# Attention and a quantised feed-forward layer: x + bo made during attention, an inner dimension padded to 768, and another order of the work on three engines

### What is the reference?

```python
# x: (4, 2048, 256); 16 heads of 16; scores get a bias linear in the distance
x = layernorm(x + attention(x) @ Wo + bo)         # attention as usual, softmax in fp32
def fp4_quant_dequant(x):                         # blocks of 16 along the last dim
    scale = max(max(abs(xb)) / 6, 1e-12)
    xn = xb / scale
    return grid[searchsorted(mid, abs(xn))] * sign(xn) * scale
def fp4_linear(x, w): return fp4_quant_dequant(x) @ fp4_quant_dequant(w).T
gate, up = fp4_linear(x, w_gate), fp4_linear(x, w_up)     # 256 -> 704
ffn = fp4_linear(silu(gate) * up, w_down)                 # 704 -> 256
out = layernorm(x + ffn)
```

### What was edited?

- A DRAM buffer for x + bo is added. During attention, once a step, SyncE loads 128 rows of x, GpSimd adds bo to them, and SyncE stores them; the FFN block loads this buffer instead of x, and its own addition on GpSimd (`xb`) and its load of bo are gone.
- The last piece of the inner dimension is padded from 64 to 128: zeros in `hq` and in the rows of `down`. The last transpose and the last matmul of the down projection are as large as the others, and ScalarE copies the second half of `hqT` with one instruction of 384 columns in place of two (256 and 64x128).
- `h_small` and its scale have two buffers.
- GpSimd: the second layernorm's variance, mean and power go ahead of `xq`, with only `nbias` between `xq` and `hq`; the first layernorm's `var_eps` of the next tile stands at the end of a body.
- ScalarE: `c` of h, then `c` of x, go ahead of the copies to `hqT`.
- VectorE: h's scale and inverse go ahead of `z`; the statistics of `z` and the addition that makes `y` go ahead of x's inverse; `add_c` and `take_from_c` of h stand ahead of those of x.

```diff
+            @block.gpsimd
+            def _(pool):
+                nc.gpsimd.memset(keep["down"][F % P:P, F // P, :], 0.0).then_inc(pad_set, 1)
+                pool.wait_ge(pad_set, 1)
 
...
+                def load_x(step):
+                    if step >= 2:
...
+                def store_x(step):
+                    sp.wait_ge(xs_added, step + 1)
...
                         if not (first and i == 0):
                             store_ctx(*((it, 0) if j else (it - 1, 1)))
+                            store_x(4 * u + i - 1)
...
                         if not (last and i == 3):
+                            load_x(4 * u + i + 1)
                             store_max(*after(it, j))
...
+                def add_bo(it, j):
+
+                    pool.wait_ge(xs_loaded[j], 16 * it + 16)
+                    nc.gpsimd.tensor_tensor(xs[j][:], xs[j][:], bo[:], ALU.add).then_inc(xs_added, 1)
+
...
                         copy(it, j)
                         normalise(2 * it + j - 2, False)
+                        add_bo(it - (1 - j), 1 - j)
                         split_max(2 * it + j)
...
-        small2, big2, c2 = (sb(n, [P, F]) for n in ("h_small", "h_big", "h_c"))
+        small2, sc2 = sb("h_small", [P, 2, F]), sb("h_scale", [P, 2, NB2])
+        big2, c2 = (sb(n, [P, F]) for n in ("h_big", "h_c"))
         am1, sc1, rs1 = (sb(n, [P, NB1]) for n in ("x_amax", "x_scale", "x_inverse"))
-        am2, sc2, rs2 = (sb(n, [P, NB2]) for n in ("h_amax", "h_scale", "h_inverse"))
-        xq, hq = sb("xq", [P, E]), sb("hq", [P, F])
+        am2, rs2 = (sb(n, [P, NB2]) for n in ("h_amax", "h_inverse"))
+        xq, hq = sb("xq", [P, E]), sb("hq", [P, HT * P])
...
-                    sp.dma_start(xn[:, j2, :], io["x"][bass.ds(n * P, P), :]).then_inc(in_loaded[j2], 16)
+                    sp.dma_start(xn[:, j2, :], scratch["xb"][bass.ds(n * P, P), :]).then_inc(in_loaded[j2], 16)
...
                 load((0, 0, 0))
-                sp.dma_start(bo[:], io["bo"].partition_broadcast(P)).then_inc(const["bo"], 16)
...
-                        sp.wait_ge(s["wo_mm"], here[0] + 1)
-                        sp.wait_ge(s["xb_done"], here[0] + 1)
+                        sp.wait_ge(s["y1"], here[0] + 1)
                         load(ahead)
...
+                nc.gpsimd.memset(hq[:, F:HT * P], 0.0).then_inc(mset, 1)
+                def var_eps(i, n):
 
                     pool.wait_ge(s[f"ag{i + 1}"], n + 1)
                     nc.gpsimd.tensor_tensor(ve[i][:], mv[i][:, 1:2], eps[:], ALU.add).then_inc(s[f"ve{i + 1}"], 1)
+
+                def rsqrt(i, n):
+
                     pool.wait_ge(s[f"ve{i + 1}"], n + 1)
                     nc.gpsimd.tensor_tensor(rstd[i][:], ve[i][:], mhalf[:], ALU.pow).then_inc(s[f"rstd{i + 1}"], 1)
...
                 def body(v, j):
-                    if t := tile(v, j, 0):
-                        rsqrt(0, t[0])
-                    if t := tile(v, j, -2):
-
-                        n = t[0]
+                    ahead, here, gate, done = tile(v, j, 1), tile(v, j, 0), tile(v, j, -2), tile(v, j, -4)
+                    if here:
+                        rsqrt(0, here[0])
+                    if gate:
+
+                        n, _, j2 = gate
                         pool.wait_ge(s_q2[2], n + 1)
                         nc.gpsimd.tensor_tensor(rs2t[:], rs2[:], tie[:], ALU.mult).then_inc(s["rs2_tie"], 1)
                         pool.wait_ge(s["rs2_tie"], n + 1)
+                        if positive(n - 1):
+                            pool.wait_ge(s_q2[4], n - 1)
+                        scale(small2[:, j2 % 2], h[:], rs2t[:], NB2).then_inc(s_q2[3], 1)
+                    if done:
+
+                        m = done[0]
+                        var_eps(1, m)
+                        if positive(m):
+                            pool.wait_ge(s["out_done"], m)
+                        nc.gpsimd.tensor_tensor(nmean[:], mv[1][:, 0:1], mone[:], ALU.mult).then_inc(s["nmean2"], 1)
+                        rsqrt(1, m)
+                    if here:
+                        n = here[0]
+                        pool.wait_ge(s_q1[6], n + 1)
                         if positive(n):
-                            pool.wait_ge(s_q2[4], n)
-                        scale(small2, h, rs2t, NB2).then_inc(s_q2[3], 1)
-                    if t := tile(v, j, 1):
-                        n, v2, j2 = t
-                        pool.wait_ge(in_loaded[j2], 32 * (v2 + 1))
+                            pool.wait_ge(s["x_tr"], n)
+                        scale(xq[:], small1[:], sc1[:], NB1).then_inc(s["xq_done"], 1)
+                    if done:
+                        pool.wait_ge(s["nmean2"], m + 1)
+                        pool.wait_ge(s["rstd2"], m + 1)
+                        nc.gpsimd.tensor_tensor(nbias[:], nmean[:], rstd[1][:], ALU.mult).then_inc(s["nbias2"], 1)
+                    if gate:
+                        n, _, j2 = gate
+                        pool.wait_ge(s_q2[6], n + 1)
                         if positive(n):
-                            pool.wait_ge(s["y1"], n)
-                        nc.gpsimd.tensor_tensor(xb[:], xn[:, j2, :], bo[:], ALU.add).then_inc(s["xb_done"], 1)
-                    if t := tile(v, j, 0):
-                        pool.wait_ge(s_q1[6], t[0] + 1)
-                        if positive(t[0]):
-                            pool.wait_ge(s["x_tr"], t[0])
-                        scale(xq, small1, sc1, NB1).then_inc(s["xq_done"], 1)
-                    if t := tile(v, j, -4):
-
-                        n = t[0]
-                        if positive(n):
-                            pool.wait_ge(s["out_done"], n)
-                        rsqrt(1, n)
-                        nc.gpsimd.tensor_tensor(nmean[:], mv[1][:, 0:1], mone[:], ALU.mult).then_inc(s["nmean2"], 1)
-                        pool.wait_ge(s["nmean2"], n + 1)
-                        nc.gpsimd.tensor_tensor(nbias[:], nmean[:], rstd[1][:], ALU.mult).then_inc(s["nbias2"], 1)
-                    if t := tile(v, j, -2):
-                        pool.wait_ge(s_q2[6], t[0] + 1)
-                        if positive(t[0]):
-                            pool.wait_ge(s["hb_tr"], t[0])
-                        scale(hq, small2, sc2, NB2).then_inc(s["hq_done"], 1)
+                            pool.wait_ge(s["hb_tr"], n)
+                        scale(hq[:, 0:F], small2[:, j2 % 2], sc2[:, j2 % 2], NB2).then_inc(s["hq_done"], 1)
+                    if ahead:
+                        var_eps(0, ahead[0])
...
                         for k in range(3, HT):
-                            w = min(P, F - k * P)
-                            mm = nc.tensor.transpose(TB[0:w, (k - 3) * P:(k - 2) * P], hq[:, k * P:k * P + w], ident[:])
+                            mm = nc.tensor.transpose(TB[:, (k - 3) * P:(k - 2) * P], hq[:, k * P:(k + 1) * P], ident[:])
                         mm.then_inc(s["hb_tr"], 1)
...
@@ -1036,8 +1074,7 @@
                         if positive(n):
                             pe.wait_ge(s["z1"], n)
                         for k in range(HT):
-                            w = min(P, F - k * P)
-                            mm = nc.tensor.matmul(DB[:, 0:E], hqT[0:w, k * P:(k + 1) * P], keep["down"][0:w, k, :],
+                            mm = nc.tensor.matmul(DB[:, 0:E], hqT[:, k * P:(k + 1) * P], keep["down"][:, k, :],
                                                   start=k == 0, stop=k == HT - 1)
                         mm.then_inc(s["down"], 1)
 
...
                 def body(v, j):
                     if t := tile(v, j, -1):
@@ -1057,20 +1094,17 @@
                         if positive(t[0]):
                             act.wait_ge(s["up"], t[0])
                         nc.scalar.copy(xqT[:], TB[:, 0:2 * P]).then_inc(s["xqT_done"], 1)
+                    if t := tile(v, j, -2):
+                        enlarge(c2[:], small2[:, t[2] % 2], s_q2, t[0])
+                    if t := tile(v, j, 0):
+                        enlarge(c1[:], small1[:], s_q1, t[0])
                     if t := tile(v, j, -3):
                         if positive(t[0]):
                             act.wait_ge(s["down"], t[0])
                         act.wait_ge(s["ha_tr"], t[0] + 1)
                         nc.scalar.copy(hqT[:, 0:3 * P], HB[:, 0:3 * P]).then_inc(s["ha_done"], 1)
-                    if t := tile(v, j, 0):
-                        enlarge(c1, small1, s_q1, t[0])
-                    if t := tile(v, j, -3):
                         act.wait_ge(s["hb_tr"], t[0] + 1)
-
-                        nc.scalar.copy(hqT[:, 3 * P:5 * P], TB[:, 0:2 * P]).then_inc(s["hb_half"], 1)
-                        nc.scalar.copy(hqT[0:64, 5 * P:6 * P], TB[0:64, 2 * P:3 * P]).then_inc(s["hb_done"], 1)
-                    if t := tile(v, j, -2):
-                        enlarge(c2, small2, s_q2, t[0])
+                        nc.scalar.copy(hqT[:, 3 * P:HT * P], TB[:, 0:3 * P]).then_inc(s["hb_done"], 1)
                     if t := tile(v, j, -1):
```

(130 more changed lines are left out.)

### What does the profiler show before the change?

How to read it: one execution, slowest core, us unless ns; L and a number is a source line. 1 busy time by engine, 2 the same in 40 slices (tenths; PEclk the granted TensorE clock), 3 DMA queues, 4 the chain that set the end, 5 groups by cost and what they waited for, 6 DMA issues and landing times. The chain is left out here.

```text
span 3552.6 us, 115846 instructions
## 1 busy us (share of the span) xinstructions
PE 3494.8 (98%) x44076; PEld 1927.3 (54%) x44076; DVE 3181.8 (90%) x3808; ACT 2561.7 (72%) x4753; POOL 645.4 (18%) x1036
## 2 busy tenths in 40 slices
PE   9989999999999999999999999999999979999998
PEld 5525544556565565465445454454445526666665
DVE  7989999999999999999999999999999928888887
ACT  5638888888888888888888888888888853333333
POOL 0000000000000000000000000000000017777776
PEclk9969999999999999999999999999999989999999
DMA  7821101020202010111101020202010011111110
GB/s 207 213 54 23 30 17 33 16 42 5 42 6 42 11 38 17 30 24 24 30 17 33 16 42 5 42 6 42 11 38 6 5 31 37 41 43 40 40 40 23
DMA packets 95521, 129.96 MB, mean 37 GB/s; under 512 B 22124, under 2 KB 83204, under 8 KB 92060
## 3 DMA queue, kind: packets, MB, share of 16 engines
q1 hardware_dynamic: 95142, 123.95, 15.2%
HBM read 81.43 MB, written 42.47 MB: 35 GB/s over the span
## 5 line engine op out<-in xcount | busy, mean ns | idle before, releaser
L723 ACT ACTIVATE probs<-ring 128x512 f32<-128x512 f32 x4096 | 2222.4, 598 | 485.8 <-PE ring L604 432.7
L733 DVE TENSOR_REDUCE slot_max<-max_bank 128x1 f32<-128x1024 f32 x2048 | 2406.0, 1214 | 169.9 <-PE max_bank L604 163.7
L604 PE MATMUL ring<-q_stack,k_stack 104*32 104x512 bf16 x16384 | 1507.3, 380 | 7.7 <-ACT probs L723 6.2
L604 PE MATMUL max_bank<-k_stack,q_stack 102*32 102x512 bf16 x16384 | 1319.2, 384 | 7.4 <-DVE slot_max L733 5.2
L628 PE MATMUL pv_bank<-probs,v_step 128*32 128x512 f32 x8192 | 1087.6, 592 | 0.2 <-ACT probs L723 0.2
L604 PEld LDWEIGHTS max_bank<-k_stack,q_stack 102*32 102x32 bf16 x16384 | 544.5, 97 | 584.0 <-issue 259.0
L604 PEld LDWEIGHTS ring<-q_stack,k_stack 104*32 104x32 bf16 x16384 | 547.0, 95 | 576.0 <-issue 199.1
L628 PEld LDWEIGHTS pv_bank<-probs,v_step 128*32 128x32 f32 x8192 | 306.7, 111 | 152.8 <-ACT probs L723 1.1
L979 PE MATMUL gu_bank<-gate_up_T,xqT 128*128 128x352 f32 x1024 | 331.1, 467 | 5.2 <-ACT xqT L1059 1.9
L577 POOL TENSOR_TENSOR max_parts<-neg_max,ones 128x16 bf16<-128x16 f32 x64 | 14.4, 226 | 1707.8 <-DVE neg_max L740 1707.8
L979 PEld LDWEIGHTS gu_bank<-gate_up_T,xqT 128*128 128x128 f32 x1024 | 185.6, 191 | 110.4 <-ACT xqT L1059 27.8
(11 more groups left out here) (93 smaller groups left out, 1934.2 us busy)
## 6 DMA issues: line engine op xcount, KB each, us to landing
k_stack<-k_parts SPq DMA_DIRECT2D x96, 256.0 KB
q_stack<-q_parts SPq DMA_DIRECT2D x90, 256.0 KB
q_parts<-parts_q SPq DMA_DIRECT2D x64, 192.0 KB, 3.2
k_parts<-parts_k SPq DMA_DIRECT2D x64, 192.0 KB, 3.4
xT<-in_xT SPq DMA_DIRECT2D x16, 512.0 KB, 4.0
context<-ctx_by_row SPq DMA_DIRECT2D x256, 32.0 KB, 1.7
ctx_in<-context SPq DMA_DIRECT2D x64, 128.0 KB, 2.2
x_in<-in_x SPq DMA_DIRECT2D x64, 128.0 KB, 2.1
```

Source lines behind the costliest of these rows:

```text
L604: mm = nc.tensor.matmul(out[32 * s:32 * s + 32, cols:cols + QC], lhs[0:rows, at + 32 * s:at + 32 * s + 32], rhs[0:rows, rhs_at:rhs_at + QC ...
L723: nc.scalar.activation(probs[:, t % (2 * HG), :], ring[RING_AT["score", t] % 3][:], ACT.Exp).then_inc(exped, 1)
L733: nc.vector.tensor_reduce(smax[:, par, n:n + 1], mbank[n % 2][:], axis=AX.X, op=ALU.max).then_inc(mslot, 1)
```

### How fast was the old version?

| | before |
|---|---|
| time, median of 3 runs | 3551.82 us (3551.44 to 3553.24) |
| profiled execution, its own time / span | 3554.39 / 3552.6 us |
| PE / PEld busy | 3494.8 us (98%) / 1927.3 us (54%) |
| DVE / ACT busy | 3181.8 us (90%) / 2561.7 us (72%) |
| POOL busy | 645.4 us (18%), nearly all in the FFN block |
| mean granted TensorE clock | 0.987 |

### What happened to the run time?

| | before | after |
|---|---|---|
| time, median of 3 runs | 3551.82 us (3551.44 to 3553.24) | 3510.66 us (3510.34 to 3510.95) |
| span of the profiled execution | 3552.6 us | 3508.4 us |
| PE / DVE / POOL busy | 3494.8 / 3181.8 / 645.4 us | 3456.7 / 3185.4 / 545.9 us |
| mean granted TensorE clock | 0.987 | 0.989 |

The account below looks back on a forecast made before the run. The prediction took a GpSimd-VectorE loop and TensorE to fill each 9.72 us FFN body, with TensorE setting the pace after; 3551.8 - 29 (FFN bodies) - 1 (block start) + 2 (attention) gave about 3524 us, range 3504 to 3549.

Parts of the forecast that it names:

- the loop between GpSimd and VectorE: FFN block, xq through hq, rstd and x back to xq: 1.55 us less, 1.0 us more, about 9.2 us a body.
- two things filled a body, the loop and TensorE: FFN block before: the GpSimd-VectorE loop and TensorE, busy 99.4% at full clock, both fill the 9.72 us body.
- TensorE sets the pace after: FFN block after: TensorE at about 9.25 us a body sets the pace, 0.47 us less over some 62 bodies, 29 us.
- TensorE's own length of a body: FFN block, TensorE: busy 99.4% of 9.72 us before, less 0.4 us for the row switch, leaves about 9.25 us.
- the switch between 64 and 128 rows: FFN block, TensorE: two gaps of 0.33 us a body, part hidden under modelled matmuls, so 0.4 us was taken.
- the addition `xb` was not on the loop: FFN block, GpSimd: the 0.91 us addition leaves, but it was finished before x_small and so not on the loop.
- The rival, that h's work ahead of x's makes the loop 9.97 us long: FFN block, VectorE and ScalarE: x1 to xq lengthens by 1.8 us, 15 us more, 3567 us; slower had 0.09.
- Allowed were 2 us: Attention: 0.9 us of GpSimd work and 256 KB of transfers a step beside an idle engine; 2 us allowed for disturbance.
- the forecast had 1: Start of the FFN block: may win another 1 us, since a load of bo goes away.

Follow-up runs that it names:

- a kernel whose body took 9.19 us: The kernel before with the padding, two buffers of h_small and GpSimd's new order, x + bo still in the FFN block: 3520.53 us, ratio 0.9909.

### Why was the prediction right, and what it mis-sized?

- **The outcome and its cause.** The forecast was 3524 us with a range of 3504 to 3549; the kernel took 3510.66 us, 41 us less than before (ratio 0.9883). The main cause is that the loop between GpSimd and VectorE, which set the 9.72 us of a body of the FFN block, became shorter than TensorE's own work, by GpSimd's new order and by the move of x + bo, and that this work fell too, from 9.41 to 9.07 us, by the padding that removes one matmul with 64 rows a tile. The padding alone left the time where it was (3552.03 us, ratio 0.9997), since the loop still took 9.73 us. All the rest without the padding gave 3533.06 us (ratio 0.9945), since the body then stopped at TensorE's 9.41 us. Together a body fell from 9.72 to 9.07 us, some 62 times.
- **That two things filled a body, the loop and TensorE: right for the loop only.** With the padding alone TensorE's busy share fell from 99.4% to 96.1% and the body stayed at 9.73 us, so the loop held it. TensorE's own work was 0.31 us shorter than the body: with everything but the padding its output projections began 9.41 us apart, body after body. The 99.4% did not show this.
- **The loop: right in kind; its size is shown only from above.** Forecast: 1.55 us less from `xq` to the operation that makes x, 1.0 us more from there to the next `xq`, 9.2 us in all. Measured, as means over 100 us: 1.75 less (5.27 to 3.52) and 1.09 more (4.45 to 5.54), 9.07 us in all; but 9.07 us is TensorE's pace, and these distances contain what waits for it, so the loop itself needs 9.07 us or less. The forecast had only the small operations moved out of the way. In fact `xq` (GpSimd's scaling of the quantised x) also fell from 1.27 to 0.62 us, two short VectorE operations before it, `x_big` and `x_small`, from 0.80 and 0.77 to 0.42 us each, and the operation that makes x stretched to 1.58 us in every other body. None of this was forecast, and that the two halves came out near the forecast is in part luck.
- **That TensorE sets the pace after: right.** Its share of 100% from 3000 to 3400 us would not show it, since it read 100% too in a kernel whose body took 9.19 us. What shows it is that its output projections begin 9.06 or 9.07 us apart in every body, and that putting the 64-row matmul back alone makes this 9.41 us and costs 25 us (3535.74 us), all of the switch's cost.
- **The mis-sized step: TensorE's own length of a body.** The forecast took 99.4% of 9.72 us as TensorE's work, took 0.4 us off for the switch between 64 and 128 rows and came to about 9.25 us; measured it is 9.07. The switch itself is worth 0.34 us (9.41 us without the padding, 9.07 with it). The other 0.3 us of the body before was the wait for `xqT`, the transposed x that the gate projection reads, and the slower start of the gate projection behind it (output projection to gate 0.98 to 1.15 us before, 0.86 after; gate 2.47 and 2.37): it was part of the 99.4% that the forecast took as work. It is the loop's doing, since ScalarE copies `xqT` behind `out_tile`, its last step of the second layernorm, which waits for GpSimd's `nbias`. 0.18 us x 62 bodies is 11 of the 13 us by which the forecast was too high.
- **That the addition `xb` was not on the loop: wrong.** It had ended before `x_small` did, but it ran beside it and held it: with the padding there, moving x + bo (and giving `h_small` a second buffer, which shows no part) took `x_small` from 0.77 to 0.43 us, the body from 9.73 to 9.45 us and the time to 3535.44 us, 17 us less than before. With everything else in place, putting it back cost 17 us as well (3527.97 us), this time mainly because the new order of VectorE wants `y` early: VectorE stood 0.67 us before `y` in half of the bodies.
- **Which order counted.** With the padding and the second buffer of `h_small`, GpSimd's order gave 3520.53 us, 32 of the 41 us. With all the rest in place, putting its old order back cost only 7 us (3517.46 us, a body of 9.17 us). With the padding and the move as well, the orders of VectorE and ScalarE made no measurable difference: 3512.40 us without them and 3510.66 with them, where the ratios to before, 0.9885 and 0.9883, lie in each other's intervals. Without the move they hurt: 3527.97 against 3520.53 us. The parts do not add up (17 and 32 us make more than 41), because TensorE's 9.07 us cut off what the loop would still give: the two parts take 0.28 and 0.54 us off a body of 9.73, which would be 8.91 us.
- **The rival, that h's work ahead of x's makes the loop 9.97 us long: it did not come.** The way from the operation that makes x to `xq` did become longer, by 1.09 us and not by the 1.8 of the rival, and the other half of the loop had more to give.
- **Attention: no disturbance seen.** Allowed were 2 us; its last matmuls begin at 2892.88 us after and at 2893.47 before, with 16.8 MB more moved, and between 2890.6 and 2895.6 us in the other eight kernels, with or without that. The FFN block's first output projection waited 10.14 us for its weights instead of 11.77; over all kernels it is 9.80 to 10.21 us without the load of bo there and 11.65 to 11.92 with it, so this gave nearly 2 us, where the forecast had 1.

### What carries over to other kernels?

An engine that is 99% busy need not set the pace. Here a loop between two others took 9.72 us and the busy engine's own work 9.41, so a saving on that engine alone showed as nothing, and a saving on the loop showed only down to 9.41 us: measure each alone and both together before one is thrown away. An engine's busy share in a full pipeline contains waits that its modelled ends hide, so take its floor from the starts of its instructions: even distances in every body, as here at 9.07 and 9.41 us, point to the engine itself. Work on an engine with slack still costs when it runs beside an operation on another engine that it holds up, or when its result is wanted at one fixed moment.

### What did the runs show of the hardware?

**A matmul with fewer rows costs a gap on each side.** Before the weight load of 64 rows and before the next of 128 the engine that loads weights stood idle for 0.33 us each, and the body with one such matmul was 0.34 us longer (22 to 25 us in all), while a transpose that loads 64 columns at 128 rows cost nothing. The Trainium skill, page "TensorEngine Tiling (Array Packing)", section "Key Properties", says that changing the tiling mode drains TensorE. The gaps agree with that; the trace shows them, and not the draining itself.

**GpSimd and VectorE held each other up for whole instructions.** In the kernel before, VectorE's and GpSimd's timeline reads:

```profile
3206.80 1.58 POOL L929 TENSOR_TENSOR h_small<-h,rs_tie 128x704 f32<-128x704 f32 x1
...
3207.93 0.74 DVE L133 SCALAR_TENSOR_TENSOR x_big<-x_c,x_small 128x256 f32<-128x256 f32 x1 [0.45 <-ACT x_c L1052]
...
3210.66 0.97 DVE L138 SCALAR_TENSOR_TENSOR h_small<-h_c,h_big 128x704 f32<-128x704 f32 x1
3210.85 0.83 POOL L924 TENSOR_TENSOR var_eps<-mean_var,eps 128x1 f32<-128x1 f32 x1
```

`x_big` takes 0.42 us in the kernel after, and here it began 0.45 us before GpSimd's `h_small` ended and took 0.74: it ended 0.29 us behind it. `var_eps`, one element a partition, takes 0.19 us elsewhere and here 0.83: it ended with VectorE's `h_small`. In the kernel after, the operation that makes x began 0.05 us ahead of GpSimd's `h_small`, took 1.58 us instead of 0.41, and ended 0.14 us behind it. Beside VectorE operations that read PSUM (`h`, `y`) or only one input into statistics, GpSimd's operations were not stretched: `xq` took 0.62 us there. The Trainium skill, page "SBUF — State Buffer", section "SBUF: two separate sides", describes an exclusive lock between the two engines, for VectorE operations in a two-port mode, or with two SBUF inputs beside a GpSimd operation that reads SBUF: the one that starts second waits for the whole instruction of the other. These durations agree with such waiting, though the operation that makes x was the stretched one although its record starts first; no run here measured the lock by itself.
